# Two wide attentions: probabilities split on query rows and turned by a transposing DMA in place of the matrix engine

### Which function is being tuned?

```python
kv = concat([context, latents], axis=1)      # 128 + 128 keys a batch tile
q = rms_norm((latents @ Wq).reshape(...), q_norm_w)
k = rms_norm((kv @ Wk).reshape(...), k_norm_w)
v = (kv @ Wv).reshape(...)
scores = einsum('bhgqd,bhkd->bhgqk', qg, k) * scale
probs = softmax(scores, axis=-1)
out = einsum('bhgqk,bhkd->bhgqd', probs, v).reshape(...) @ Wo
```

### Which lines change?

- Probabilities are normalised and split while they still lie with queries on the partitions. `normalise` (DVE), `probs_T` (PE) and the evictions `pT_hi` (ACT) and `pT_lo` (DVE) go. In their place ACT writes the float16 high part, `probs * inv_total`, into `hid` (`probs_hi`, four instructions), and DVE writes the low part, `probs * inv_total - high`, beside it (`probs_lo`, four instructions).
- SP then turns both parts by one transposing DMA a step (`turn_probs`): 128 partitions by 2048 float16 (n = 0) or 1024 (n = 1), in blocks of 128 by 128, from `hid` into `pT`. `attend` waits for the DMA's semaphore (`w_turned`). For n = 0 `pT` holds one unit, and a DMA waits for the `attend` of the unit before; for n = 1 it holds two.
- `TILES, LATE = (2, 1), (0, 1)`: for n = 1 `attend` stands at the end of PE's step and the output projection and its evictions come a step later (with two banks for them, Y and S1).
- Keys and values are projected two units ahead, in two banks in turn (KV and PT0), with two buffers for the normed keys; the step orders of PE, ACT and DVE are rewritten. `out_proj` is no longer split around `turn_k`, and `sum_q` stands before it.
- SP's weight loads of these stages now stand in its list at fixed steps, behind that step's `turn_probs`.

The diff, cut to its core:

```diff
+            def turn_probs(n, s):
+                U = n * UNITS + s
+                runs = 2 * HPG * TILES[n]
+                sp.wait_ge(w_phi, U + 1)
+                sp.wait_ge(w_plo, U + 1)
+                if U:
+                    sp.wait_ge(w_attn, U if n == 0 else max(U - 1, UNITS))
+                at = p_turned_slot(s, TILES[n])
+                sp.dma_start_transpose(pT_flat[:, at:at + runs * S].rearrange("p (r t) -> p r t", r=runs),
+                                       p16[:, 0:runs * S]).then_inc(w_turned, 16)
...
+            for n in range(2):
+                for s in range(UNITS):
+                    turn_probs(n, s)
+                    for k in wide_loads(n, s):
+                        load_item(k)
...
                 def attend(U, s):
-                    pe.wait_ge(w_plo, U)
-                    if s + 4 < UNITS:
-                        pe.wait_ge(w_meanq, U + 5)
+                    pe.wait_ge(w_turned, 16 * U)
                     if s >= 2:
                         pe.wait_ge(w_olo, U - 1)
...
                         scores(U, s)
-                    if s == 0:
-                        sum_q(U - 1, -1)
-                    if s < UNITS - 1:
+                    if s < UNITS - 2:
                         project_kv(U, s)
-                    if s >= 1:
+                    if s < UNITS - 4 and tiles == 1:
+                        sum_q(U - 1, s - 1)
+                    if s >= 1 and not LATE[n]:
                         attend(U, s)
...
                         project_q(U, s)
-                    if s < UNITS and tiles == 2:
-                        probs_T(U, s)
-                    if s >= 1:
-                        out_proj(U, s, 0)
-                    if s < UNITS and tiles == 1:
-                        probs_T(U, s)
                     if s < UNITS - 1:
                         turn_k(U, s)
-                    if s >= 1:
-                        out_proj(U, s, 1)
...
+                    if s < UNITS - 4 and tiles == 2:
+                        sum_q(U - 1, s - 1)
+                    if s >= 1 + LATE[n]:
+                        out_proj(U - LATE[n], s - LATE[n], 0)
+                        out_proj(U - LATE[n], s - LATE[n], 1)
...
+                    if LATE[n] and 1 <= s <= UNITS:
+                        attend(U, s)
...
+                    def probs_hi():
+                        if s < UNITS:
+                            act.wait_ge(w_inv, U + 1)
+                            if U:
+                                act.wait_ge(w_turned, 16 * U)
+                            for h in range(HPG):
+                                pr = probs[:, par, h * width:(h + 1) * width].rearrange("p (j t) -> p j t", j=tiles)
+                                op = act.activation(p_part(0, h, tiles), pr, ACT.Copy, scale=inv_total[:, par, h:h + 1])
+                            op.then_inc(w_phi, 1)
...
+                    def probs_lo():
+                        if s < UNITS:
+                            dve.wait_ge(w_phi, U + 1)
+                            for h in range(HPG):
+                                pr = probs[:, par, h * width:(h + 1) * width].rearrange("p (j t) -> p j t", j=tiles)
+                                op = dve.scalar_tensor_tensor(p_part(1, h, tiles), pr, inv_total[:, par, h:h + 1],
+                                                              p_part(0, h, tiles), ALU.mult, ALU.subtract)
+                            op.then_inc(w_plo, 1)
```

More of the change, by code:

```diff
@@ L171, in wide_pieces, with loads_in, wide_loads @@
     return []
+TILES, LATE = (2, 1), (0, 1)
+def loads_in(n):
+    loads = {}
+    for s in range(-1, UNITS + 1):
+        for k, p in wide_pieces(n, s):
+            if p == PIECES - 1 and k + 2 < len(ITEMS):
+                loads[k + 2] = s + 1
+    return loads
+WIDE_LOADS = [loads_in(n) for n in range(2)]
+FIRST_LOAD = [min(t) for t in WIDE_LOADS]
+def wide_loads(n, s):
+    return [k for k in sorted(WIDE_LOADS[n]) if min(WIDE_LOADS[n][k], UNITS - 1) == s]
 DOWN_LATE = [(FP - 1) * B - 2, (FP - 1) * B - 1, FP * B - 4, FP * B - 3, FP * B - 2, FP * B - 1]
@@ L324, in sum_bank, with y_bank, kv_bank @@
         def sum_bank(p):
-            return bank[S1 if p < 3 else Y if p < 5 else O]
+            return bank[S1 if p < 3 else Y if p < 5 else PT1]
+        def y_bank(n, u):
+            return bank[S1 if LATE[n] and u % 2 else Y]
+        def kv_bank(u):
+            return bank[(KV, PT0)[u % 2]]
         def quad(q):
@@ L1043, in wide @@
                 project_q(U - 1, -1, (0,))
+                project_kv(U - 1, -1)
                 turn_k(U - 1, -1)
@@ L1046, in wide @@
                 sum_q(U - 2, -2)
-                for s in range(UNITS + 1):
+                for s in range(UNITS + 1 + LATE[n]):
                     step(s)
@@ L1419, in query_root, with keys_of @@
                     root(chain, 0, 4)
+                def keys_of(u):
+                    for j in range(tiles):
+                        act.activation(squares[:, (4 + j) * P:(5 + j) * P], kv_bank(u)[:, 2 * j * P:(2 * j + 1) * P],
+                                       ACT.Square, accum_out=sumsq[:, j:j + 1])
+                    kv = kv_bank(u)[:, 0:tiles * 256].rearrange("p (j s) -> p j s", j=tiles)
+                    act.activation(v_hi[:, u % 4, 0:width].rearrange("p (j s) -> p j s", j=tiles), kv[:, :, P:2 * P],
+                                   ACT.Copy, scale=UNSCALE).then_inc(w_vhi, 1)
                 def prologue():
@@ L1437, in prologue @@
                         act.wait_ge(w_meank, U)
[L1438 to L1443 removed]
+                    keys_of(0)
                     act.wait_ge(w_meank, U + 1)
@@ L1510, in step, with keys_T @@
+                    def keys_T():
+                        if s < UNITS - 1:
+                            act.wait_ge(w_kT, U + 2)
+                            act.activation(kT_hi[:, 0:width], kv_bank(s + 1)[:, 0:width], ACT.Copy).then_inc(w_khi, 1)
                     if tiles == 2:
                         soft()
+                        out_hi()
+                        probs_hi()
+                        keys_T()
                         keys()
-                        out_hi()
+                        if s + 5 < UNITS:
+                            queries(s + 5)
@@ L1676, in norm_tile @@
                     dve.wait_ge(ln_T, n * B + b - 3)
+                if n in (3, 7) and b == 2:
+                    dve.wait_ge(w_turned, 16 * (n // 4 + 1) * UNITS)
                 slot = (flow_slot if n == 2 else xn_slot)[b % 4]
```

254 lines of the change are left out of this document (130 added, 124 removed).

### Where does the old version spend its time?

One profiled execution on the slowest core, in us unless ns is written; L12 is line 12 of the kernel. 1 busy time (PEld: TensorE's weight loads), 2 busy tenths in 40 slices (PEclk: granted clock), 3 DMA queues, 4 the chain that ended last, 5 costly groups with the idle time before them and its releaser, 6 DMA issues.

```text
span 2316.9 us, 40947 instructions
## 1 busy us (share of the span) xinstructions
PE 2142.1 (92%) x15200; PEld 1272.1 (55%) x15200; DVE 1707.7 (74%) x4395; ACT 1254.7 (54%) x3529; POOL 206.8 (9%) x211
## 2 busy tenths in 40 slices
PE   4888999999999999999976798999899999999878
PEld 2554444556666666666653455444565555556444
DVE  6677555777777777777768676757788888888873
ACT  3665211466666666666642565334667676666521
POOL 3762000000000000000000354000000000000010
PEclk9999999999999999999988998999999999999989
DMA  4000112010010001000000000111001111011000
GB/s 185 20 11 18 56 38 72 37 46 19 29 46 19 28 20 42 33 19 10 28 19 19 20 20 20 55 64 46 24 23 46 35 41 46 20 47 41 19 1 37
DMA packets 10709, 82.16 MB, mean 35 GB/s; under 512 B 1424, under 2 KB 1424, under 8 KB 3088
## 3 DMA queue, kind: packets, MB, share of 16 engines
q1 hardware_dynamic: 10512, 79.54, 9.5%
HBM read 77.44 MB, written 2.10 MB: 34 GB/s over the span
## 4 chain that ended last, share of the span: by engine, by line
PE 78%; DVE 12%; ACT 4%; issue 3%; POOL 1%; DMA 0%; SPq 0%; ACTq 0%; DVEq 0%; POOLq 0%
PE bank L566 68%; PE bank L951 3%; PE bank L957 2%; PE bank L677 1%; PE bank L967 1%; ACT probs L1472 1%; DVE wa_lo L1625 1%; DVE stats L1648 1%; DVE xnT_lo L1689 1%; PE bank L693 1%; PE bank L694 1%; DVE xn L1678 1%; DVE probs L2095 1%; DVE negmax_n L1805 1%; DMA raw<-in_w_qkv_dram 0%
## 5 line engine op out<-in xcount | busy, mean ns | idle before, releaser
L566 PE MATMUL bank<-xnT_hi,wa_hi 128*128 128x512 f16 x736 | 278.9, 379 | 4.0 <-PE bank L566 2.7
L566 PE MATMUL bank<-xnT_hi,wa_lo 128*128 128x512 f16 x736 | 278.9, 379 | 0.0
L566 PE MATMUL bank<-xnT_lo,wa_hi 128*128 128x512 f16 x736 | 278.9, 379 | 0.0
L1472 ACT ACTIVATE probs<-bank,negmax,rms_r 128x256 f32<-128x256 f32 x256 | 141.1, 561 | 189.8 <-DVE negmax L2068 189.8
L566 PE MATMUL bank<-wo_hi,oT_hi 128*128 128x512 f16 x576 | 222.4, 386 | 15.6 <-DVE oT_lo L2107 14.7
L566 PE MATMUL bank<-wo_hi,oT_lo 128*128 128x512 f16 x576 | 222.1, 386 | 0.0
L566 PE MATMUL bank<-wo_lo,oT_hi 128*128 128x512 f16 x576 | 222.0, 385 | 0.0
L566 PE MATMUL bank<-wa_hi,xnT_hi 128*128 128x512 f16 (+3 forms) x640 | 203.7, 324 | 5.6 <-DVE xnT_lo L1689 2.4
L566 PE MATMUL bank<-wa_lo,xnT_hi 128*128 128x512 f16 (+3 forms) x640 | 203.5, 323 | 0.0
L566 PE MATMUL bank<-wa_hi,xnT_lo 128*128 128x512 f16 (+3 forms) x640 | 203.3, 323 | 0.0
L566 PE MATMUL bank<-wa_lo,ctxT_hi 128*128 128x256 f16 x576 | 158.1, 275 | 0.0
(11 more groups left out here) (280 smaller groups left out, 5630.5 us busy)
## 6 DMA issues: line engine op xcount, KB each, us to landing
raw<-in_w_qkv_dram SPq DMA_DIRECT2D x18, 1536.0 KB, 6.6
raw<-in_w_out_dram SPq DMA_DIRECT2D x18, 1024.0 KB, 4.9
raw<-in_w_ffn_dram SPq DMA_DIRECT2D x15, 1024.0 KB, 4.8
raw<-in_w_ffn0d_dram SPq DMA_DIRECT2D x7, 512.0 KB, 3.6
x<-in_x_dram SPq DMA_DIRECT2D x4, 512.0 KB, 5.5
expert_b<-in_expert_b_dram SPq DMA_DIRECT2D x1, 2048.0 KB, 9.5
raw<-in_w_ffn3b_dram SPq DMA_DIRECT2D x2, 1024.0 KB, 4.7
out_dram<-x SPq DMA_DIRECT2D x1, 2048.0 KB, 6.3
```

Source lines behind the costliest of these rows:

```text
L566: mm = pe.matmul(dst, l, r, start=start and k == 0, stop=stop and k == n - 1)
L1472: op = act.activation(probs[:, par, h * width:(h + 1) * width], src, ACT.Exp, bias=negmax[:, par, h:h + 1], scale=scale, accum_out=total[: ...
```

### What were the times without the change?

| | |
|---|---|
| median of 3 runs | 2320.05 us (2320.05 to 2321.43) |
| the profiled execution | 2319.4 us, span 2316.9 us |
| PE busy | 2142.1 us, 92% of the span |
| DVE busy | 1707.7 us, 74% |
| ACT busy | 1254.7 us, 54% |
| POOL busy | 206.8 us, 9% |
| DMA engines, mean | 35 GB/s |
| mean granted TensorE clock | 0.977 of full speed |

### Did it help?

The kernel now needs 3.1% less time.

The changed kernel takes **2247.61 us** (median of 4 runs, 2244.11 to 2251.43) against 2320.05 for the kernel before in the same series (2319.31 to 2321.43): a ratio of 0.9687, with a 95% interval of 0.9669 to 0.9705. That is 72 us less, where 89 were forecast.

What follows compares the result with a forecast made beforehand. PE's list was taken to bound both attentions; from 2319.4 us, first attention -46 and -8.4, second -35 and -2.4, ends +3, together -89, gave 2230.6 profiled, 2231 us as median; range 2210 to 2350.

Steps and rivals of the forecast that it cites:

- What PE loses: Transposes leave PE: 0.88 us a step in the first attention (11.78 to 10.90), 0.60 in the second (8.83 to 8.23).
- Which loop takes over: First attention: ACT with DVE between row maxima, 11.09 us (wide weight piece) or 10.82 (narrow); step 11.0, saving 46 us.
- the price of the split instructions: ACT's at 0.435 us, DVE's at 0.423, from 264-column twins; four together 1.42 and 1.45 us.
- T: Time from a transposing DMA's issue to its semaphore: taken as 5.0 us, under 4 for the second attention's half.
- the second loop: First attention, through the DMA: 16.9 + T us for two steps; an 11.0 step holds while T is below 5.1.
- the third: First attention loop of DMA, attend, eviction and both splits: T + 5.0 us in a single step, taking over at T = 7.
- The first attention's last four intervals: Steps without queries to project, at the first attention's end: from 12.1 us to T + 5.0 = 10.0 each, -8.4.
- The second attention: PE's step falls by 0.60 us to 8.23: -35 us over 59 steps and -2.4 for its four last.
- Loads, ends: Weight loads behind the transposing DMA hidden or nearly; first attention's end and second's extra late step together +3 us.
- The first, a DMA not quite hidden: Rival, first attention: T between 5.5 and 7.2 lengthens steps; total gain about -57 to -20 us; chance 0.17.
- The second: Rival: the DMA paces the first attention, T above 7.4, kernel slower, 2430 us at T = 9; chance 0.18.
- The third, blocks one after another: Rival, both attentions: sixteen blocks turned in sequence, 25.6 and 12.8 us a transfer, about 3880 us; chance 0.05.

Runs made afterwards that it cites:

- run 7: Changed kernel with DVE's weight piece moved into its wait for ACT and the first attention's transposing DMA issued as two early halves: 2218.03 us, ratio 0.9568.
- run 5: Changed kernel with the split instructions multiplying by a constant 1/16 instead of the reciprocal of the sums, in both attentions: 2228.96 us.
- run 1: Changed kernel with DVE's weight piece moved from the end of its step to where DVE waits for ACT, first attention only: 2226.83 us, ratio 0.9595.
- run 6: Changed kernel with the first attention's transposing DMA cut in two, each half issued once ACT or DVE has written it: 2241.09 us, ratio 0.9665.
- run 4: Changed kernel with each step's weight load issued ahead of that step's transposing DMA instead of behind it: 2247.06 us, ratio 0.9682.

### Why was the prediction right, and where it was off?

- **What PE loses: right.** Its own work of 10.9 us a step shows as the 10.88 of run 7, and as 11.74 with 0.88 put back.
- **Which loop takes over: right. Its length: off.** The forecast made ACT and DVE's loop as long as PE's list and took 11.0. The step that failed is the price of the split instructions, 0.435 and 0.423 us from columns copied with a constant scale; they measured 0.514 and 0.480. In the loop stands 1.60 for 1.32: 11.09 and 10.82 become 11.37 and 11.10, to the hundredth what the trace shows. Run 5 shows the cause, and run 1 that the loop is the bound. (With its own overlap of 0.1 the forecast's two groups would be 1.44 and 1.39 us, not 1.42 and 1.45; that changes little.)
- **Where the 18.5 us went** (46 forecast less 27.5 measured). The forecast had PE hold the narrow steps at 10.9, so the price costs 0.28 in a wide step and 0.20 in a narrow one. That makes 11.6 over the 52 regular steps, read from run 6, whose transfers leave no long ones; the late landings make 4.7 of these 59 intervals (669.97 less run 6's 665.31), and the first three intervals about 2, since they took 37.5 us where they had taken 37.8 before and the forecast counted 11.0 for each.
- **The price could have been read.** The forecast named it, "a more costly scale operand could add 0.1", and did not take it, though the trace of before showed it. ACT's copy of 512 columns from a bank takes 598 ns, and 690 with a scale from SBUF (`w_comb`); DVE's instruction that scales a bank and adds or subtracts a tile takes 683, and 744 with that scale:

```profile
L1528 ACT ACTIVATE pT_hi<-bank 128x512 f16<-128x512 f32 x92 | 49.7, 598 | 0.0
...
L2005 DVE SCALAR_TENSOR_TENSOR bd_lo<-bank,w_comb,bd_hi 128x512 f16<-128x512 f32 x46 | 34.2, 744 | 0.0
...
L1409 ACT ACTIVATE bd_hi<-bank,w_comb 128x512 f16<-128x512 f32 x46 | 31.7, 690 | 0.0
L2084 DVE SCALAR_TENSOR_TENSOR x<-bank,x 128x512 f32<-128x512 f32 x46 | 31.4, 683 | 0.0
```

  The Trainium skill (ScalarE: Activation LUTs, What ACT_TABLE_LOAD costs) gives about 93 ns for each scale or bias that an ACTIVATE reads from SBUF; run 5's 88 ns agrees.
- **T: taken too long, harmlessly.** 5.0 was taken, 4.3 measured; for half the data 3.1, "under 4". With the measured splits the second loop is (17.4 + 4.3) / 2 = 10.85, under 11.10, so hidden. At 5.8 it is 11.6, or 23.2 for two steps; the transfer of the changed kernel that took 5.77 lies in two steps of 11.37 and 11.99, 23.36, and the pairs around the other late ones of the regular steps come within 0.2 us of 17.4 + T too. So the second loop, over two steps, was rightly formed: the third, 5.77 + 5.5 = 11.3 in a single step, could not have made one of 11.99. 256 KB more take 1.2 us more, an estimated 218 GB/s, and a fixed 1.9 us remain of the 3.1. The Trainium skill (DMA: Bandwidth & Descriptors, Latency and other measured facts) gives 261 GB/s for a transposing DMA on one kernel; the rate here is lower, and the fixed part comes on top.
- **The first attention's last four intervals:** -8.4 forecast, -7.1 measured, near by luck: with T at 4.3 the forecast's T + 5.0 would have been 9.3 us, with the measured splits 9.8, and they take 10.3 in the mean. What the rest is stays open.
- **The second attention: right, a little short.** -37.4 forecast, -43.7 measured: a step of 514.04 / 63 = 8.16 for 8.23. PE's small waits went too, as the forecast's lower bound had it: a usual step fell from 8.79 to 8.12, 0.07 more than the transposes.
- **Loads, ends:** +3 forecast, +3.7 measured, but not where it was put: nothing was added behind the second attention, and the +3.7 is within what those stretches vary by. Where the loads stand in SP's list costs nothing (run 4).
- **The rivals.** The first, a DMA not quite hidden, came true in about ten steps and for 5.3 us, not as a pace. The second did not: the changed kernel's T is never above 5.8. The third, blocks one after another, fell: 16 blocks of 128 x 128 land in 4.3 us. The Trainium skill's 1309 ns for one (VectorE: DVE Perf Modes, The three transpose paths) does not add up over the blocks of a transfer here.
- **The signs.** "PE busy above 97% in both" came true, 97.6% and 99.6%, though PE no longer set the first attention's pace; that sign could not tell the forecast's 11.0 from 11.37.

### What carries over to other kernels?

Price a new instruction by a row with the same kinds of operands, not only the same size: a scale from SBUF took 0.20 to 0.28 of a forecast 0.78 us a step. When work is moved off the busiest engine, add up the next loop to a tenth of a us, and look for a piece in it that can stand where the engine waits anyway; here that was worth 21 us. A transfer that is needed late in a step can be cut so that its first part leaves before the second is made.

### What did the runs show of the hardware?

That a transfer lands 1 to 1.5 us late in steps where an instruction-fetch packet is in flight was not expected: up to 5.8 us for 4.3, 6.2 in run 1, and in five traces 48 of 49 late ones had a packet of 16 KB beside them and the last a smaller one. A packet is not enough by itself, since in the same traces 34 transfers with one of 16 KB landed in time.
